# Attention after GroupNorm: transposed maxima in other PSUM banks, and assembly of heads interleaved with the rows of maxima

### What is the reference?

```python
def attention(x, w_qkv, w_proj, b_proj):       # x: (8, 384, 32, 32), 8 heads of 48
    tokens = x.reshape(B, C, N).transpose(0, 2, 1)          # N = 1024 tokens
    qkv = (tokens @ w_qkv.T).reshape(B, N, 3, nh, hd).transpose(2, 0, 3, 1, 4)
    q, k, v = qkv[0], qkv[1], qkv[2]
    attn = softmax(einsum('bhnd,bhmd->bhnm', q, k) * hd ** -0.5, axis=-1)
    out = einsum('bhnm,bhmd->bhnd', attn, v).transpose(0, 2, 1, 3).reshape(B, N, C)
    out = out @ w_proj.T + b_proj
    return out.transpose(0, 2, 1).reshape(B, C, H, W)

x = x + attention(groupnorm32(x), w_qkv, w_proj, b_proj)
```

### What does the change do?

SyncE's order of work is another: it sends row 4, then assembles the queries of head 5; row 5, queries of head 6; row 6, queries of head 7; row 7, keys of head 5; rows 8 and 9, keys of head 6; rows 10 and 11, keys of head 7. Before, rows 4, 5 and 6 were followed by the queries of heads 5, 6 and 7 and the keys of head 5 in one stretch, then row 7, keys of head 6, row 8, keys of head 7.

The second turn of the finished outputs moves from period 40 to 43, and so to the other output bank; the fourth, in period 64, uses `sm_ps[1]`. The turns of the maxima of halves 8 to 14 use an output bank in place of `sm_ps[0]`; the maximum products of those halves no longer wait for the copy of that row, and the value products that next use the bank do.

```diff
@@ -75,8 +75,9 @@
     AUX += [(s, "v", i) for i, s in enumerate((2, 4, 6, 7, 10, 11, 20, 22, 24, 32, 40, 48, 56, 62, 64, 70))]
     AUX += [(s, "qk", QK_BEFORE + i) for i, s in enumerate((-2, 0, 14, 16, 30, 38, 46, 54))]
 
-    TURN_PERIOD = (39, 63)
-    AUX += [(2 * (TURN_PERIOD[t] + part), "turn", 2 * t + part) for t in range(CT - 1) for part in range(2)]
+
+    TURN_PERIODS = (39, 43, 63, 64)
+    AUX += [(2 * period, "turn", i) for i, period in enumerate(TURN_PERIODS)]
     AUX.sort()
     V_LOW_SLOT = 0
     FIRST_PERIOD = -2
@@ -95,6 +96,8 @@
             BANK_OF.append(("score", i + 2 if kind == "gn" or i < NH else i - NH))
         elif n <= LAST_OTHER:
             BANK_OF.append(("score", n % SCORES))
+        elif slot >= STEPS:
+            BANK_OF.append(("sm", 1))
         else:
 
             late = slot >= 2 * FIRST_VALUES or (kind, i) == ("qk", 2 * QK_BEFORE - 1)
@@ -121,6 +124,10 @@
 
 
     KEYS_PAIR = 5
+
+    def row_with_values(n):
+
+        return 4 * n + 4 > max(slot for slot, kind, _ in AUX if kind == "v") // 2 and n < HALVES - 1
 
     def low_by_dve(g):
 
@@ -245,7 +252,7 @@
 
         def aux_bank(n):
             kind, i = BANK_OF[n]
-            return score_ps[i] if kind == "score" else o_ps[i][:]
+            return score_ps[i] if kind == "score" else (o_ps, sm_ps)[kind == "sm"][i][:]
 
         every = slice(None)
         W_LOWS = [(Q, every, slice(0, P)), (K, every, slice(0, P)), (Q, every, slice(P, C)), (K, every, slice(P, C)),
@@ -327,6 +334,9 @@
                 return qk[0:D, 0, 0, :], qk[0:D, 0, CT, :]
             return qx[u][UP:KD, :], qk2[u][UP:KD, :]
 
+        def row_bank(n):
+            return (o_ps[(n + 1) % 2][:] if row_with_values(n) else sm_ps[0][:])[0:QT, 0:P]
+
         def v_heads(i):
 
             part, mt = divmod(i, NT)
@@ -376,13 +386,13 @@
                 assemble_q(u)
 
             rows_sent = 1
-            for rows, queries, keys in ((2, (), 2), (3, (), 3), (4, (), 4), (7, (5, 6, 7), 5), (8, (), 6), (9, (), 7)):
+
+            for rows, assemble, u in ((2, assemble_k, 2), (3, assemble_k, 3), (4, assemble_k, 4), (5, assemble_q, 5), (6, assemble_q, 6),
+                                      (7, assemble_q, 7), (8, assemble_k, 5), (10, assemble_k, 6), (12, assemble_k, 7)):
                 for n in range(rows_sent, rows):
                     row(n)
                 rows_sent = rows
-                for u in queries:
-                    assemble_q(u)
-                assemble_k(keys)
+                assemble(u)
             for n in range(rows_sent, HALVES):
                 row(n)
             for half in range(NH):
@@ -458,6 +468,8 @@
                     pe.wait_ge(aux_free, free_before(n))
                 if halves_before(n):
                     pe.wait_ge(o_free, halves_before(n))
+                if BANK_OF[n][0] == "sm":
+                    pe.wait_ge(sm_free, STEPS // 2)
                 bank = aux_bank(n)
                 if kind == "gn":
 
@@ -505,7 +517,7 @@
                 if c >= RING:
                     pe.wait_ge(sm_free if second else excess_ready, c // 2)
                 n = c // NT - 1
-                if c % NT == 2 and n > 0:
+                if c % NT == 2 and n > 0 and not row_with_values(n):
                     pe.wait_ge(row_ready, n)
                 q, k = max_operands(u)
                 diff = k_diff[0:D, u % 2, :] if u == 0 else k_diff[UP:KD, u % 2, :]
@@ -514,9 +526,13 @@
 
             def row_turn(n):
 
-                pe.wait_ge(excess_ready, min((NT * (n + 1)) // 2 + 1, STEPS // 2))
+                if row_with_values(n):
+                    pe.wait_ge(o_free, n - 2)
+                    pe.wait_ge(aux_free, max(m + 1 for m, (slot, _, _) in enumerate(AUX) if slot // 2 <= 4 * n + 4))
+                else:
+                    pe.wait_ge(excess_ready, min((NT * (n + 1)) // 2 + 1, STEPS // 2))
                 pe.wait_ge(max_ready, n + 1)
-                nc.tensor.matmul(sm_ps[0][0:QT, 0:P], max_neg[:, n % 2, :], ident[:], start=True, stop=True).then_inc(row_turned, 1)
+                nc.tensor.matmul(row_bank(n), max_neg[:, n % 2, :], ident[:], start=True, stop=True).then_inc(row_turned, 1)
 
             def open_scores(g):
 
@@ -549,6 +565,8 @@
                     pe.wait_ge(o_free, n - RING + 1)
                 if mt == 0 and others_before(n):
                     pe.wait_ge(aux_free, others_before(n))
+                if mt == 0 and row_with_values(n + 1):
+                    pe.wait_ge(row_ready, n + 1)
                 if n == 0 or g >= STEPS // 2 and n == HALVES // 2:
                     pe.wait_ge(aux_free, AUX_NUMBER["v", mt + NT * (n > 0)] + 1)
                 pe.wait_ge(plo_dve if low_by_dve(g) else plo_pool, lows_before(g))
@@ -823,7 +841,7 @@
                 if n >= 3:
                     dve.wait_ge(row_done, 16 * (n - 2))
                 dve.wait_ge(row_turned, n)
-                nc.vector.tensor_copy(max_t[:, n % 2, :], sm_ps[0][0:QT, 0:P]).then_inc(row_ready, 1)
+                nc.vector.tensor_copy(max_t[:, n % 2, :], row_bank(n)).then_inc(row_ready, 1)
 
             def key_differences(u):
                 if u == 0:
```

### What did one profiled run look like?

One profiled execution on the slowest core, in us unless ns is written; L12 is line 12 of the kernel. 1 busy time (PEld: TensorE's weight loads), 2 busy tenths in 40 slices (PEclk: granted clock), 3 DMA queues, 4 the chain that ended last, 5 costly groups with the idle time before them and its releaser, 6 DMA issues. The chain is left out here.

```text
span 203.3 us, 4855 instructions; the slowest of 8 cores (201.4 to 203.3 us)
## 1 busy us (share of the span) xinstructions
PE 177.9 (87%) x1832; PEld 94.3 (46%) x1832; DVE 150.1 (74%) x353; ACT 130.1 (64%) x210; POOL 123.5 (61%) x131
## 2 busy tenths in 40 slices
PE   0049995999999999999999499999999999899993
PEld 0046442653464545454556064554553555445651
DVE  1469959765768697889697248899899898767254
ACT  2039375456777886968788259599799799464210
POOL 7000089302458666957695529789989999699200
PEclk9999999999999999999999669999999999999999
DMA  5892003432012020000033302000000000000025
GB/s 126 234 318 96 0 17 102 130 102 59 18 45 60 1 61 0 7 0 3 0 95 98 105 0 61 0 3 2 3 0 3 0 3 2 3 0 3 0 105 206
DMA packets 6655, 10.55 MB, mean 52 GB/s; under 512 B 1512, under 2 KB 2664, under 8 KB 6632
## 3 DMA queue, kind: packets, MB, share of 16 engines
q1 hardware_dynamic: 6632, 10.25, 17.4%
HBM read 3.93 MB, written 1.57 MB: 27 GB/s over the span
## 5 line engine op out<-in xcount | busy, mean ns | idle before, releaser
L1056 POOL TENSOR_TENSOR p_lo<-p_f 128x512 f16<-128x512 f32 x71 | 88.3, 1254 | 43.5 <-ACT p_f L683 43.2
L683 ACT ACTIVATE p_f<-score_ps 128x1024 f32<-128x1024 f32 x64 | 65.2, 1019 | 5.2 <-PE score_ps L542 5.2
L844 DVE CUSTOM_DVE_ANT_0 pair_max<-sm_ps,excess 128x512 bf16<-128x512 f32 x64 | 44.1, 689 | 16.5 <-ACT excess L706 15.5
L706 ACT ACTIVATE excess<-sm_ps 128x512 f32<-128x512 f32 x64 | 38.3, 598 | 25.7 <-PE sm_ps L512 24.4
L858 DVE TENSOR_TENSOR p_lo<-p_f 128x512 f16<-128x512 f32 x57 | 47.1, 828 | 1.5 <-ACT p_f L683 1.5
L558 PEld LDWEIGHTS o_ps<-v_sb,p_f 128*128 128x128 bf16 x512 | 37.8, 98 | 15.5 <-issue 8.8
L558 PE MATMUL o_ps<-v_sb,p_f 128*128 128x97 f16 x512 | 44.9, 206 | 0.0
L560 PE MATMUL o_ps<-v_sb,p_lo 128*128 128x49 f16 x512 | 43.1, 186 | 0.0
L536 PE MATMUL score_ps<-qx,kx 112*128 112x512 f16 (+1 forms) x128 | 39.0, 386 | 3.4 <-DMA qx<-max_t 3.0
L542 PE MATMUL score_ps<-qk,kx 48*128 48x512 f16 x128 | 39.6, 388 | 0.0
L560 PEld LDWEIGHTS o_ps<-v_sb,p_lo 128*128 128x128 f16 x512 | 37.6, 97 | 0.8
(11 more groups left out here) (138 smaller groups left out, 277.3 us busy)
## 6 DMA issues: line engine op xcount, KB each, us to landing
p_f<-w_qkv_t SPq DMA_DIRECT2D x3, 576.0 KB, 10.6
x_res<-x SPq DMA_DIRECT2D x6, 256.0 KB, 6.4
out<-x_res SPq DMA_DIRECT2D x6, 256.0 KB, 2.1
qk<-qk SPq DMA_DIRECT2D x12, 96.0 KB, 2.2
qx<-qk SPq DMA_DIRECT2D x11, 96.0 KB, 2.2
kx<-qk SPq DMA_DIRECT2D x11, 96.0 KB, 2.3
wp_st<-w_proj_t SPq DMA_DIRECT2D x1, 576.0 KB, 11.7
qx<-qk SPq DMA_DIRECT2D x5, 64.0 KB, 2.0
```

Of the source, the lines that this page charges most:

```text
L683: nc.scalar.activation(p_f[:, r:r + 2, :].rearrange("p r n -> p (r n)"), score_all[:, b * HALF:(b + 2) * HALF], ACT.Exp, scale=SCALE)\
L706: nc.scalar.activation(excess[:, k % 2, :], sm_ps[0][:], ACT.Relu).then_inc(excess_ready, 1)
L844: nc.vector.tensor_tensor_reduce(pair_max[:, k % 2, :], sm_ps[1][:], excess[:, k % 2, :], 1.0, LEAST, ALU.add, ALU.max, max_row[:, n % 2, ...
L1056: nc.gpsimd.tensor_tensor(p_lo[:, r, :], p_f[:, r, :], p_hi[:, r, :], ALU.subtract).then_inc(plo_pool, 1)
```

### How fast was the old version?

| What | Value |
| --- | --- |
| time, median of 2 runs | 204.56 us (204.06 to 205.06) |
| profiled execution, its own time | 205.2 us |
| span of its slowest core (core 1) | 203.3 us; the 8 cores 201.4 to 203.3 us |
| granted TensorE clock, the 8 cores | 0.974 to 0.983 |
| TensorE matmul busy | 177.9 us (87%) |
| VectorE busy | 150.1 us (74%) |
| ScalarE busy | 130.1 us (64%) |
| GpSimd busy | 123.5 us (61%) |

### Faster or slower?

Faster: a run takes 3.9% less time than it did.

The changed kernel takes 196.64 us (median; 195.17 to 200.26), beside 204.72 us for the kernel before: a ratio of 0.961, with a 95% interval of 0.957 to 0.965.

A forecast was written before the change was run, and what follows sets the result against it. The prediction took TensorE to set the pace in the steady loop: 204.56 - 4.7 (stall and clock) - 1.0 (second output turn) - 0.2 (later rows in output banks) = 198.7 us, with a range of 196.8 to 201.0 us.

The forecast's parts named there:

- the sizing of the sum: Whole kernel: gains of 4.7, 1.0 and 0.2 us taken from 204.56 us, leaving 198.7 us.
- That the stall is paid twice: At row 7, mid-span: TensorE's 3.0 us wait costs idle time, then slow products behind it at a granted clock of 0.50.
- The size of stall and clock: Around half 7: 13.6 us to the next row against 8.6 us for the following one; 4.7 us gained, stall and clock together.
- The output turns: Second output turn no longer waits for the first's copy in its bank; 1.0 us counted of TensorE's 1.4 us there.
- The rows in other banks: Later rows turned in output banks free maximum products from a wait on VectorE, not shown among TensorE's rows; 0.2 us.
- The case for a slower kernel: Value products wait 0.8 us for VectorE's copy in seven halves, clock drop 1.7 us, stall only half removed: 205.5 us.

### Why was the prediction right in its mechanism and too small in its sizes?

The main cause is SyncE's order of issue. (A row is the maxima of one half head, turned by TensorE, copied by VectorE and sent by SyncE; its time below is that of the copy.) The maxima of half 7 were ready at 108.76 us, but their DMA stood behind the long stretch of assembly and was issued at 113.13 us; TensorE waited 3.0 us for it and then ran 5.93 us of products at half clock. With the new order alone the DMA goes out when the row is ready, and the interval from row 7 to row 8 falls from 13.55 to 7.73 us. That is 5.8 us of the 8 us gained. The step that failed is the sizing of the sum: each of its three gains, 4.7, 1.0 and 0.2 us, was too small.

**That the stall is paid twice: right.** With nothing changed but useless products in the wait, the granted clock stayed at 1.00 and the interval was 10.87 us. The idle time, not the transfers, lowered the clock. The Trainium skill's page "TensorE: Matmul & The Clock Gate", section "What's actually happening", says that the clock's default state is the throttled one and that activity releases it; the trace agrees, with 0.50 behind the idle stretch and 1.00 from 120.70 us on.

**The size of stall and clock: 4.7 us forecast, 5.8 us measured.** The forecast read the cost of the stall by comparing neighbouring intervals: it took the following interval, 8.6 us, as the undisturbed one and added some work for this half. But that interval held a delay of its own, the second output turn: with the turn moved it is 7.88 us, with or without the rows in other banks. And the half in question isn't longer: undisturbed it takes 7.73 us. The other reading at hand, 3.0 us idle plus half of the time at half clock, would have given 6.0 us.

**The output turns, in which TensorE turns the finished outputs: 1.0 us forecast, 1.95 us measured** (from row 8 to row 15: 54.05 us with the old places, 52.10 us with the new ones). The forecast took 1.0 us of the 1.4 us that TensorE's products stand idle before these turns, and gave no reason for taking less than all. The intervals that hold the turns gave back 1.54 us: 1.03 us for the fourth, and 0.72 us for the second, less 0.21 us where it now stands. The other 0.41 us came from row 10 to 11, which holds no output turn; VectorE's work there became shorter, and a maximum product's weights waited 0.56 us for it in place of 0.98 us. No term of the forecast covers that, and its cause stays open. In the kernel before, the view of waits also lists the weight loads:

```profile
PEld o_ps L492 <- DVE ot L819: 2.4, 2, 1.5
```

These 2.4 us were too much: the weight loads' idle time begins while the products before are still running. The Trainium skill's page "Perfetto Trace Analysis", section "Tensor Engine Instruction (MATMUL, LD_WEIGHTS)", says that the profiler estimates the end of a TensorE instruction. The trace fits that, with products of 0.39 us that start 0.22 us apart, on one engine; even so, the products' 1.4 us came near the 1.54 us.

**The rows in other banks: 0.2 us forecast, 0.99 us measured** (52.10 us against 51.11 us). The forecast said that no wait of this kind shows among TensorE's rows. It doesn't, but it was there: the first maximum product behind a row started 0.25 us after the score product it follows, once the row had been copied, and with the row in an output bank it starts beside it. This holds for all seven rows; four of the seven intervals gave back 0.21 to 0.30 us each, the others next to nothing. A list of idle times misses a late start that another product covers.

**The case for a slower kernel didn't come about.** The forecast priced a new wait of the value products for VectorE's copy at 0.8 us in each of seven halves; this wait appears nowhere among TensorE's waits. The 0.8 us was a misreading: the row shows VectorE idle until TensorE has turned the maxima, and not TensorE waiting for VectorE. Its total of 205.5 us doesn't follow from its terms either: 198.7 us, seven times 0.8 us, 1.7 us and half of the 4.7 us make 208.4 us.

Inside the loop the parts add up to 5.8 + 1.95 + 0.99 = 8.8 us, of which the total shows 8.1 us. The rest isn't settled: the time is that of the slowest core, and the opening varies by more than this from core to core. Between the two profiled cores the account closes: 8.76 us in the loop and 0.95 us in the opening (row 7 copied at 108.48 us before, at 107.53 us after) are the 9.7 us between their spans of 203.3 and 193.6 us.

### What carries over to other kernels?

A queue that issues in program order needs its short, urgent transfers ahead of long stretches that can wait: look for the gap between "ready" and "issued". Price a stall of TensorE as idle time plus the slow products behind it, read where the granted clock falls and rises; don't price it by a neighbouring interval before seeing that this one is free of waits. Where a buffer is freed by another engine, compare start times too, since a late start behind another product shows in no list of idle times; and measure each interval of a loop, since a gain can also come in one that the change doesn't touch.

### What was not expected of the hardware?

The idle time may not lower the clock each time. In the executions of the kernel before that were timed beside the experiments, a core now and then kept a granted clock of 1.000 over its whole span; two such cores spanned 197.1 and 197.7 us, the other cores of the same executions 199.3 to 202.7 us. No trace of these cores is kept, so that they had the same stall isn't shown; in the profiled execution all eight cores waited, for 2.9 to 3.6 us. On its slowest core the clock fell 2.1 us after the last product's end, and 5.9 us of work went by at half clock before it rose. With fifty products of 128 columns in the wait it stayed at 1.00, at no cost beyond the wait itself: the first score product began 6.26 us after the row's copy, and 6.29 us after it without them.
